# A table-lookup and interaction kernel: the first 256 rows as two chunks of 128, and more units with the batch on the partitions

**Trace summary.** One profiled execution on the slowest core, in us unless ns is written; L12 is line 12 of the kernel. 1 busy time (PEld: TensorE's weight loads), 2 busy tenths in 40 slices (PEclk: granted clock), 3 DMA queues, 4 the chain that ended last, 5 costly groups with the idle time before them and its releaser, 6 DMA issues.

```text
span 426.9 us, 9631 instructions
## 1 busy us (share of the span) xinstructions
PE 382.8 (90%) x2912; PEld 220.4 (52%) x2912; DVE 331.9 (78%) x360; ACT 324.5 (76%) x2626; POOL 282.3 (66%) x336
## 2 busy tenths in 40 slices
PE   0234899999989999999989999999989999999997
PEld 0113345454554656455655656455655656455656
DVE  1022999999988767999889767999889767999831
ACT  1000499999993999999953999999953999995731
POOL 5777777777774777667777877787777876063200
PEclk9999999999999999999999999999999999999999
DMA  4777893111110111101111111111111010000000
GB/s 119 147 169 158 198 262 83 29 26 30 26 29 12 24 29 27 28 12 24 22 29 29 20 26 30 26 20 25 21 30 27 20 28 15 2 2 1 2 2 0
DMA packets 13637, 19.29 MB, mean 45 GB/s; under 512 B 5584, under 2 KB 6928, under 8 KB 13584
## 3 DMA queue, kind: packets, MB, share of 16 engines
q1 hardware_dynamic: 5392, 10.27, 10.3%
q0 software_dynamic: 8192, 8.40, 9.8%
HBM read 18.65 MB, written 0.00 MB: 44 GB/s over the span
## 4 chain that ended last, share of the span: by engine, by line
PE 73%; ACT 9%; DVE 6%; POOL 5%; issue 4%; DMA 2%; DVEq 0%
PE bil L633 29%; PE bil L618 16%; PE z_ps L653 15%; ACT rows_prod L443 9%; POOL gathered L384 5%; PE side_ps L680 5%; PE side_ps L685 3%; DVE prod L526 2%; PE bil L601 2%; DMA gathered<-in_tbl,ids_sb 1%; PE bil L716 1%; DVE rows_prod L517 1%; PE z_ps L670 1%; PE bil L740 1%; DVE prod L533 1%
## 5 line engine op out<-in xcount | busy, mean ns | idle before, releaser
L443 ACT ACTIVATE rows_prod<-rows_prod 128x64 f32<-128x64 f32 x1296 | 309.6, 244 | 70.7 <-DVE rows_prod L517 70.5
L384 POOL DMA_INDIRECT gathered<-in_tbl,ids_sb x256 | 242.4, 947 | 79.4 <-issue 75.1
L443 ACT ACTIVATION_READ_ACCUMULATOR rows_prod<-rows_prod 128x1 f32 x1296 | 246.8, 190 | 0.0
L526 DVE TENSOR_TENSOR prod<-bil,emb 128x1024 f32<-128x1024 f32 x128 | 153.0, 1217 | 38.1 <-PE bil L633 37.7
L633 PE MATMUL bil<-emb,k_sb 64*128 64x256 f32 x1280 | 167.4, 393 | 6.9 <-DVE emb L505 5.3
L633 PEld LDWEIGHTS bil<-emb,k_sb 64*128 64x128 f32 x1280 | 119.9, 190 | 73.2 <-issue 29.3
L517 DVE TENSOR_TENSOR rows_prod<-bil,gathered 128x1024 f32<-128x1024 f32 x96 | 114.5, 1215 | 2.9 <-PE bil L618 2.6
L618 PE MATMUL bil<-k_sb,emb 64*128 64x512 f32 x384 | 96.4, 602 | 0.0
L653 PE MATMUL z_ps<-prod,sel_sb 128*32 128x512 f32 x576 | 82.5, 602 | 0.0
L402 POOL TENSOR_TENSOR rows_prod<-rows_prod 128x512 f32<-128x512 f32 (+4 forms) x60 | 36.4, 607 | 42.9 <-DVE rows_prod L517 39.0
L618 PEld LDWEIGHTS bil<-k_sb,emb 64*128 64x128 f32 x384 | 34.4, 187 | 23.7 <-DVE prod L526 12.5
(11 more groups left out here) (33 smaller groups left out, 80.4 us busy)
## 6 DMA issues: line engine op xcount, KB each, us to landing
k_sb<-in_k_blocks SPq DMA_DIRECT2D x24, 256.0 KB, 4.9
gathered<-in_tbl,ids_sb POOLq DMA_INDIRECT x256, 2.5
k_sb<-in_k_blocks SPq DMA_DIRECT2D x8, 192.0 KB, 5.8
inner<-in_dense_rows SPq DMA_DIRECT2D x64, 1.0 KB
w_sb<-in_w SPq DMA_DIRECT2D x1, 1024.0 KB
k_sb<-in_k_blocks SPq DMA_DIRECT2D x8, 64.0 KB, 4.6
w_sb<-in_w SPq DMA_DIRECT2D x1, 512.0 KB
ids_sb<-in_ids SPq DMA_DIRECT2D x1, 128.0 KB, 2.1
```

What stands on the lines that cost most here:

```text
L384: pool.indirect_dma_start(gathered[:, q % 2, t, field * EMBED:(field + 1) * EMBED], None, tables[field], bass.IndirectOffsetOnAxis(ap=ids_ ...
L443: last = act.activation(row, row, ACT.Copy, accum_out=z_rows[:, t, half, col:col + 1])
L526: dve.tensor_tensor(out, x_y[:, :, :], both.to_broadcast([P, 2, BANK]), ALU.mult)\
```

**Timings so far.**

| what | value |
|---|---|
| time, median of 3 | 429.21 us |
| profiled execution, its span | 426.9 us |
| PE busy | 382.8 us (90%) |
| DVE busy | 331.9 us (78%) |
| ACT busy | 324.5 us (76%) |
| POOL busy | 282.3 us (66%) |
| DMA queue q1 (weights and small loads) | 10.27 MB |
| DMA queue q0 (gathers) | 8.40 MB |

**Task.**

```
e = jnp.stack([tbl_0[ids[:, 0]], ..., tbl_31[ids[:, 31]]], axis=1)   # 1024 x 32 x 64
p, q = e[:, ROW_IDX], e[:, COL_IDX]                                  # the 496 pairs i < j
z = jnp.einsum('bne,hne,bnh->bn', p, kernel, q)                      # kernel: 64 x 496 x 64
h = jnp.concatenate([z, dense_ctx], axis=1)                          # 1024 x 512
h = jnp.maximum(h @ W_top1 + b_top1, 0.0)                            # 512
h = jnp.maximum(h @ W_top2 + b_top2, 0.0)                            # 256
y = h @ W_top3                                                       # 1
```

**Patch.** The chunks are of 128, 128, 256, 256 and 256 rows. In a chunk of 128 rows a fields unit takes two parts, with products of 128 columns, so that it still fills its two banks. Fourteen pairs of parts in place of twelve are worked with the batch on the partitions: in a chunk of 256 rows that is 28 batch, 28 fields and 8 inner units, and in a chunk of 128 rows 14 batch, 14 fields and 8 inner units. Each chunk has an order of units of its own, written out. Of the row sums of batch units VectorE takes 20 in place of 3, GpSimd 16 in place of 12, and ScalarE the other 76 in place of 81. The groups in which TensorE sums `prod` have new sizes and lags. All weights are asked for at the start (before, the loads from the fifth quad on waited for earlier quads). The gathered rows lie in a ring of four tiles of 128 rows in place of two chunks. The first layer of a chunk of 128 rows is one piece in place of two.

```diff
+CHUNK_TILES = [1, 1, 2, 2, 2]
+CHUNKS = len(CHUNK_TILES)
+TILES = sum(CHUNK_TILES)
+FIRST_TILE = [sum(CHUNK_TILES[:q]) for q in range(CHUNKS)]
+CHUNK_OF = [q for q in range(CHUNKS) for _ in range(CHUNK_TILES[q])]
+ROWS = [P * tiles for tiles in CHUNK_TILES]
+NQUAD = CHUNKS * QUADS
...
-ORDER = ["", "ff", "bbbb", "fbffbf", "bbfbbbfb", "fffbffbfbb", "fbbffffbffbf", "bfffbffbfbffff"]
+OWN = [[n for n in range(NPART) if PARTS[n][0] == k] for k in range(QUADS)]
+
+
+BATCH_PAIRS = [0, 0, 2, 1, 3, 2, 3, 3]
+FIRSTS = [[OWN[k][1 + m * k + x] for x in range(0, k - 1, 2) for m in range(2)][:BATCH_PAIRS[k]] for k in range(QUADS)]
+FIRST_PARTS = [n for firsts in FIRSTS for n in firsts]
+
+
+def field_pairs(k):
+
+    parts = [n for n in OWN[k][1:] if n not in FIRST_PARTS and n - 1 not in FIRST_PARTS]
+    pairs, left = [], []
+    for n in parts:
+        if n + 1 in parts and PARTS[n + 1][1] == PARTS[n][1] and PARTS[n][2] % 4 == 0:
+            pairs.append((n, n + 1))
+        elif not any(n in pair for pair in pairs):
+            left.append(n)
+    pairs += [(left[i], left[i + 1]) for i in range(0, len(left), 2)]
+    return sorted(pairs)
+
+
+FIELD_PAIRS = [field_pairs(k) for k in range(QUADS)]
+SLOTTED = [n for k in range(QUADS) for n in [OWN[k][0]] + [n for pair in FIELD_PAIRS[k] for n in pair]]
+NS = len(SLOTTED)
+
+
+ORDERS = ['i0 i1 f1 i2 b2 b2 i3 b3 i4 f3 f4 b4 b4 i5 b5 f5 f5 b5 i6 b4 b6 i7 f6 b7 f3 b7 f6 f6 b7 b6 f7 f7 f5 f7 b6 f7',
+ 'i0 i1 f1 i2 b2 i3 b2 i4 b3 i5 f5 b5 b4 b4 i6 b5 i7 f3 b6 f6 f4 f3 b7 b7 f7 f5 b6 b7 f6 f5 f6 b4 f7 f7 b6 f7',
+ 'i0 i1 i2 b2 b2 b2 b2 i3 f3 b3 f3 i4 b4 b4 b4 b4 b4 f4 i5 b5 f5 f5 f3 f5 b5 b3 f5 i6 b6 f6 b5 f6 f3 b6 i7 b7 '
+ 'f1 f7 f5 b6 f4 b6 b7 b7 f7 b4 f6 f7 f6 f6 f1 f5 f7 f6 b5 f7 b6 b7 f7 b7 b7 b6 f7 f7',
+ 'i0 i1 f1 i2 b2 i3 b2 f3 i4 b4 b4 b3 b2 i5 b5 b5 b5 b4 f5 f5 f5 i6 f5 b6 f5 f6 b2 i7 f7 b4 b7 f3 f6 b6 f6 b7 '
+ 'b7 f5 b6 f7 b4 f6 b3 f3 b6 f3 f7 f4 b7 b4 b6 f6 f6 f1 b5 f7 b6 f4 f7 f7 b7 f7 f7 b7',
+ 'i0 i1 f1 i2 b2 i3 f3 b2 i4 f1 b4 i5 b5 f5 b5 i6 b4 f6 f3 b6 b6 f4 f6 b4 b3 b6 f6 f5 f6 b5 b4 b4 f3 f4 b6 b4 '
+ 'f5 b5 i7 f5 b3 b7 f6 b6 f3 f5 f7 b2 f7 f7 f6 b2 f7 f5 b7 f7 b7 b7 f7 f7 b7 b7 b6 f7']
...
+    for q in range(CHUNKS):
+        halves = CHUNK_TILES[q] == 1
+        waiting = {}
+        for k in range(QUADS):
+            waiting["i", k] = [((OWN[k][0],), 0)]
+            waiting["f", k] = [(pair, 0) for pair in FIELD_PAIRS[k]] if halves \
+                else [((n,), 0) for pair in FIELD_PAIRS[k] for n in pair]
+            waiting["b", k] = [((n, n + 1), t) for n in FIRSTS[k] for t in range(CHUNK_TILES[q])]
+        for word in ORDERS[q].split():
+            parts, t = waiting[word[0], int(word[1])].pop(0)
+            units.append((q, {"i": "inner", "f": "fields", "b": "batch"}[word[0]], int(word[1]), parts, t))
+        assert not any(waiting.values())
     return units
 
 
...
-SUM_UNITS = [[5, 27, 46], [], [], []]
-POOL_UNITS = [[], [5, 35, 44], [5, 35, 44], [5, 20, 34, 39, 47, 57]]
-GATHERED_AT = [80, 97, 168, 236, 290]
...
+
+VECTOR_SUMS = {0: 5,
+ 6: 18,
+ 11: 28,
+ 18: 52,
+ 20: 53,
+ 23: 59,
+ 27: 71,
+ 29: 78,
+ 31: 78,
+ 34: 85,
+ 41: 102,
+ 48: 118,
+ 51: 131,
+ 59: 148,
+ 61: 149,
+ 75: 182,
+ 76: 182,
+ 78: 186,
+ 90: 220,
+ 111: 263}
+
+POOL_SUMS = {70: 200,
+ 86: 248,
+ 87: 248,
+ 91: 253,
+ 92: 255,
+ 93: 256,
+ 94: 256,
+ 95: 257,
+ 96: 257,
+ 99: 257,
+ 103: 257,
+ 104: 257,
+ 105: 257,
+ 107: 257,
+ 108: 257,
+ 110: 257}
 assert not set(VECTOR_SUMS) & set(POOL_SUMS)
 FOLDS = 5
 
 BIL_RING, PROD_RING, ROWS_RING, IN_RING = 3, 8, 5, 4
-
-SUM_GROUPS = [4, 2, 4, 2, 2, 2, 2, 2, 2, 2, 2, 2, 2, 2, 4, 2, 2]
-BATCHES = len(SUM_GROUPS)
-GROUP_ENDS = [sum(SUM_GROUPS[:b + 1]) for b in range(BATCHES)]
-assert GROUP_ENDS[-1] == NS
-GROUP_BATCHES = GROUP_ENDS.index(32) + 1
+ZROWS_RING = 1
+GATHER_RING, GATHER_SETS = 4, 3
+
+
+SUM_GROUPS = [[1, 1, 2, 2, 4, 2, 3, 1, 2, 2, 2], [2, 3, 1, 2, 5, 4, 1, 1, 1, 2], [2, 5, 1, 2, 2, 2, 2, 3, 5, 3, 5, 2, 2],
+ [2, 4, 2, 2, 1, 2, 1, 1, 3, 2, 1, 5, 4, 2, 2, 1, 1], [3, 2, 5, 5, 4, 3, 3, 3, 4, 4]]
 REDUCE_LAG = 3
-SUM_LAG = 2
...
+HEAD_UNITS = [[19, 22, 35], [8, 31, 45], [15, 33, 46, 55], [12, 17, 25, 40]]
+TRANSPOSE_LEAD = 2
+K_FREE = 8
+SUM_LAG = 3
 SEL_WIDTH = 30 + 32
...
+PIECES = [["l1", "l2", "l3"] if tiles == 1 else ["l1a", "l1b", "l2", "l3"] for tiles in CHUNK_TILES]
...
-            for k in range(1, 4):
+            for k in range(1, K_FREE):
                 load_k(k)
-            for k in range(4, QUADS):
-                sp.wait_ge(emb_kept, k - 3)
+            for k in range(K_FREE, QUADS):
+                sp.wait_ge(emb_kept, k - K_FREE + 1)
...
+            def gather(q, k, f, t):
+                tile, field = FIRST_TILE[q] + t, 4 * k + f
                 pool.indirect_dma_start(
-                    gathered[:, q % 2, t, field * EMBED:(field + 1) * EMBED], None, tables[field],
-                    bass.IndirectOffsetOnAxis(ap=ids_sb[:, q * CT + t, field:field + 1], axis=0),
-                ).then_inc(quad_gathered[n % (2 * QUADS)], 16)
+                    gathered[:, tile % GATHER_RING, field * EMBED:(field + 1) * EMBED], None, tables[field],
...
+            for q in range(CHUNKS):
+                for k in range(QUADS):
+                    for f in range(4):
+                        for t in range(CHUNK_TILES[q]):
+                            for v in POOL_SUMS:
+                                if POOL_SUMS[v] == gathers_before(q) + (4 * k + f) * CHUNK_TILES[q] + t:
+                                    fold_rows(v)
+                            if k == 0 and f == 0:
+                                tile = FIRST_TILE[q] + t
+                                if tile >= GATHER_RING:
+                                    pool.wait_ge(unit_multiplied, STARTS[CHUNK_OF[tile - GATHER_RING] + 1])
+                            gather(q, k, f, t)
...
+                    at = emb_at(q, c)
+                    if len(parts) == 1:
+                        both = emb[:, at:at + 2, :].rearrange("p c b -> p (c b)").unsqueeze(1)
+                        dve.tensor_tensor(out, x_y[:, :, :], both.to_broadcast([P, 2, BANK]), ALU.mult)\
+                           .then_inc(unit_multiplied, 1)
+                    elif PARTS[parts[1]][1] == m:
+                        four = emb[:, at:at + 4, 0:P].unsqueeze(1).to_broadcast([P, 2, 4, P])
+                        dve.tensor_tensor(out.rearrange("p s (c b) -> p s c b", b=P),
+                                          x_y[:, :, :].rearrange("p s (c b) -> p s c b", b=P), four, ALU.mult)\
+                           .then_inc(unit_multiplied, 1)
+                    else:
+                        both = emb[:, at:at + 2, 0:P].unsqueeze(1).to_broadcast([P, 4, 2, P])
+                        dve.tensor_tensor(out.rearrange("p s (m c b) -> p (s m) c b", m=2, b=P),
+                                          x_y[:, :, :].rearrange("p s (m c b) -> p (s m) c b", m=2, b=P), both, ALU.mult)\
+                           .then_inc(unit_multiplied, 1)
                     return
...
+                for x, part in enumerate(parts):
+                    for i in range(2):
+                        at = (2 * x + i) * rows
+                        for s in range(2):
+                            half = slice(s * EMBED, (s + 1) * EMBED)
...
+                            last = pe.matmul(out[:, s, at:at + rows], k_sb[half, 2 * part + i, :],
+                                             emb[half, emb_at(q, j), 0:rows], start=True, stop=True)
...
+            def reduce_group(b):
+                q, phase = GROUP_CHUNK[b], GROUP_PHASE[b]
+                rows = ROWS[q]
+                pe.wait_ge(unit_multiplied, GROUP_UNITS[b][-1] + 1)
+                if b and b == FIRST_GROUP[q, phase]:
+                    pe.wait_ge(z_copied, 2 * q + phase)
+                for u in GROUP_UNITS[b]:
+                    _, kind, k, parts, _ = UNITS[u]
+                    a = SUM_INDEX[u] % PROD_RING
+                    for i, slot in enumerate(slots_of(u)):
+                        bank, row = slot_row(slot)
+                        col, r = row // 32, row % 32
+                        out = z_ps[32 * col:32 * (col + 1), 0:2 * rows]
+                        if kind == "inner" and i == 1:
+                            n = q * QUADS + k
+                            placed = sum(1 for x in range(n % IN_RING, n + 1, IN_RING))
+                            pe.wait_ge(dense_placed[n % IN_RING], 32 * placed)
+                            moving = inner[:, n % IN_RING, :, 0:rows]
+                            out = out.rearrange("p (h b) -> p h b", h=2)
+                        elif kind == "inner":
+                            moving = prod[:, a, 0, 0:2 * rows]
...
+                            moving = prod[:, a, i % 2, i // 2 * HALF:i // 2 * HALF + 2 * rows]
+                        writes = WRITES[q, bank, col]
+                        last = pe.matmul(out, sel_sb[:, 30 - r:62 - r], moving, start=slot == writes[0],
```

(194 more changed lines are left out.)

301 lines of the change are left out of this document (127 added, 174 removed).

**After the run.** The edit cost 5.1% of the run time.

The kernel after takes 450.81 us (median of 4 runs, 450.6 to 452.46) against 429.36 us for the kernel before on the same chip. The ratio is 1.0512, with an interval of 1.0493 to 1.053. The prediction was 420 us, with a range of 410 to 430. The profiled execution has a span of 448.3 us, 21.4 more than the 426.9 of before.

The account below looks back on a forecast made before the run. The prediction took gathers to bound the first chunk and PE (TensorE) the rest. Less waiting at the start (-13), units moved to batch (-4) and the cost of halves (+8) sum to -9 from 429.2: 420 us, range 410 to 430.

Parts of the forecast that it names:

- What bounds the kernel: Whole kernel: gathers of 1.26 us each feed the first chunk; from then on PE (TensorE) is the limit, 78.59 of 80 us.
- The weights must all be there by about 50 us: Start: all weights needed by about 50 us, which the DMA engines, at a share of 0.77 with 171 GB/s, just manage.
- The waiting at the start shrinks by 13 us: First chunk: 128 rows get a quad every 5 us, so waiting falls from about 35 to about 22 us, -13.
- the halves cost 8: 128-row chunks: products of 128 columns with a weight load each, eight more inner units, one more network run, +8 us.
- the 5 forecast: First 256 rows: the -13 us of waiting at the start taken together with the +8 us for the halves.
- Sixteen units moved from fields to batch: All chunks: saves PE 8 us of sums; VectorE gets 17 more row sums, 21 us; half the gain counted, -4.
- The strongest way to a slower kernel: Paired fields units: weight load paces 128-column products, 1.73 us per unit in place of 0.87; about 436 us; slower overall 0.12.

**Why the prediction was wrong.**

The forecast was 420 us and the kernel took 450.81. The main cause, 11.6 of the 21.4 us lost, is that TensorE waited for a small dense row queued behind all weights, and then ran at half clock. The rest, about 10 us, is that the last 768 rows became dearer with more batch units, other row sums and new orders, where the forecast had a gain. The forecast's terms, one by one:

- **What bounds the kernel.** It read that the gathers feed the first chunk (1.26 us each) and that TensorE sets the pace after that. This was right in the main, for TensorE waited 33.8 us for gathers before the change; but 38.3 us of the chain in that chunk (48.5 to 86.8 us) lie on ScalarE's row sums, which the forecast left out.
- **"The weights must all be there by about 50 us, which the DMA engines just manage."** This is the step that missed the largest single cost. TensorE never waited for a weight, but it did for a dense row of 0.5 KB. That row stood on SyncE's queue behind 8.4 MB of weights of the pairs, whose last parts were still landing, and 1.6 MB of the network's. TensorE idled 9.64 us for it, and then ran until about 59 us at a granted clock of half (0.50 and 0.60 of full over the two stretches of 5 us from 50 to 60 us, the second of which holds 1 us at full; 1.00 in both without that idle time). **With the dense rows of quads 4 to 7 left out, the kernel took 439.17 us, 11.6 less of the 21.4 lost.** With them moved ahead of the network's weights only, it took 445.22 us, and the row still waited for the pairs' weights (3.8 us of idle TensorE). With the pairs' weights paced as before the change, it took 451.64 us, so that they are asked for early is not the point by itself: the dense rows stood behind them and the network's in either case, with 7.2 us of idle TensorE. Before the change the same order was harmless: TensorE came to quad 4's sums only at 68 us, 10 us after SyncE had asked for their dense rows, and waited for none. The Trainium skill says in "DMA: Bandwidth & Descriptors", Queues, rings and completion order, that on each DMA engine descriptors are consumed in ring order; the trace agrees, since taking the network's 1.6 MB out from ahead of the row brought it 5.8 us sooner.
- **"The waiting at the start shrinks by 13 us, and the halves cost 8."** The mechanism was right and both sizes came out smaller. Without the dense wait TensorE idles 126.36 - 96.96 = 29.4 us in the first 256 rows, against 123.88 - 2.77 - 84.69 = 36.4 before: 7 us instead of 13. TensorE's busy time there grew by 9.5 us, but 6.5 of that is the network of the first 128 rows, moved up from the stretch behind; with the two small networks costing 13.0 us against 12.2 for one large, about 4 us are new work. Net, the first 256 rows got 3 us cheaper, near the 5 forecast, but these rows also hold more batch units than before. Against a kernel in four chunks of 256 with as many batch units, whose second chunk starts at 128.60 us, they are 128.60 - 126.36 + 6.5 - 0.8 = about 8 us cheaper. So the split isn't the loss; between 3 and 8 us its worth isn't told apart from that of the order of units. Merging the first 256 rows into one chunk again gave 458.04 us and disturbed the second chunk too, which took 112 us.
- **"Sixteen units moved from fields to batch save 8 us of TensorE's sums, half of which VectorE eats, -4."** This step failed in its sign, and it is the second cause. Without the dense wait, rows 256 to 511, rows 512 to 767 and the rest take 1.1, 2.8 and 2.8 us more than before, and the first of these have 5.7 us less of the network to do, which moved ahead of them. So the last 768 rows cost 1.1 + 5.7 + 2.8 + 2.8 = 12.4 us more. The 3 us gained in the first 256 rows go off that, and 9.2 us of span are left (436.1 against 426.9).

  A kernel with four chunks of 256, the order of the quads and even groups, so with the 28 batch units as its main difference, took 447.78 us, 18.6 more than before, and 103 and 101 us for its second and third chunk against 95.7 and 95.5. Its rows 512 to 767 took 101.39 us, 5.9 more than before: TensorE idled 6.0 us instead of 1.4, its bilinear products took 68.1 us instead of 64.8, and only the sums fell, from 20.7 to 18.6.

  Where TensorE was stopped, VectorE was full. A batch unit needs only 0.86 us of TensorE where a fields unit and its sum need 1.4, while VectorE needs 1.13 us from one multiply to the next for either; so where batch units, inner units and row sums came together (21 us of that chunk), VectorE was busy 20.97 of 21.00 us, and TensorE was stopped twice for about 1.1 us. Three pairs of PSUM banks carry TensorE's lead; that more would have helped is argued, and no run changed their number. That VectorE sets the pace of the whole is not shown either: ScalarE, which does 76 of the 112 row sums, was full in stretches too, and 46% of that kernel's chain through rows 256 to 511 lies on it.

  The dearer products are seen, but not their reason: in the chain a unit takes 0.86 us right behind another one and 1.06 to 1.14 us behind a group of sums or a pause, in both kernels.

  In the chunk of rows 512 to 767 of the kernel after, fields and inner products fell by 3.8 us (40.8 to 37.0), batch products rose by 4.7 (24.0 to 28.7), and the sums rose by 0.4 (20.7 to 21.1) instead of falling by 2; TensorE's idle time rose by 1.2. Under the new orders these rows take 98.2 us, against 101.4 in the order of the quads.
- **Why the sums didn't fall.** TensorE sums a group of units into four column groups, and a round is one sum in each of the four. The new groups have odd sizes, and units in them whose rows lie in the same column groups, so that by the kernel's code 18 even rounds a chunk became 22 to 24. "TensorEngine Tiling (Array Packing)" of the Trainium skill, Key Properties, says that different tiles can execute in parallel, and the trace agrees: the same 144 instructions took 21.12 us in uneven groups and 18.56 in even ones. But that alone didn't shorten a chunk (98.24 to 98.65 us), and neither did cutting VectorE's row sums by 4.9 us in that chunk (98.24 to 98.21). The two were not tried together.
- **The strongest way to a slower kernel** was to be a product of 128 columns held up by its weight load, at 436 us. The direction was hit by another mechanism; this one didn't happen. A paired fields unit of 16 such products takes 0.89 us, as one of 8 with 256 columns takes 0.86.

What stays open: why exactly the last 768 rows cost 12.4 us more. The dearer products, the uneven sums and TensorE's stops were each seen, but none was removed without moving the others, and whether the stops come from VectorE alone or from ScalarE too was not tested.

**What to carry to other kernels.**

When a change makes the start faster, list every transfer, however small, that the earlier consumer will now need sooner, and what stands ahead of it on its queue: here 0.5 KB behind 10 MB cost 11.6 us. Work moved off the busiest engine is a gain only where the engines that take it over have room in that stretch. Here VectorE's mean of 85% against TensorE's 98% did not show the room: in 21 us of one chunk VectorE was full, and TensorE had to wait for it.

**What the runs showed of the hardware beyond what was expected.**

TensorE stood from 44 to 54 us. Its granted clock was still 1.00 at 47 to 48 us, was at its lower level (0.50, 1.2 of 2.4 GHz) from 49 us on to 59 us, and was 1.00 after that. With the wait left out it was 1.00 from 45 to 60 us. A product of 128 columns in float32 cost half of one with 256 (16 in 0.89 us against 8 in 0.86), although each has a weight load of its own whose record lasts about 190 ns: the loads overlap with the products before them and with each other. And a request can hold the engine that makes it: behind 8.4 MB of weights, SyncE's requests for two of the network's loads took 3.46 and 8.15 us, where the same two took 0.50 us each before the change.
